# Cross-attention: who empties the ring of PSUM banks, VectorE alone or VectorE and ScalarE

**Profile.** The page is one execution under the profiler, slowest core; times in us unless marked ns, Lnnn a source line. Parts: engine busy times, 40 slices in busy tenths (PEclk is TensorE's granted clock), DMA queues, the critical chain, the costliest instruction groups (busy, mean ns, idle before and its releaser), DMA issues. The chain is left out here.

```text
span 1003.5 us, 22350 instructions
## 1 busy us (share of the span) xinstructions
PE 914.7 (91%) x8720; PEld 452.9 (45%) x8720; DVE 800.5 (80%) x1738; ACT 595.3 (59%) x697; POOL 160.5 (16%) x231
## 2 busy tenths in 40 slices
PE   1748999998389999999999999999999997999998
PEld 1425555555112333333333333333333325888887
DVE  7955677765599999999999999999999924655554
ACT  2414444445305787878878878788788795422221
POOL 8546223333100000000000000000000003200000
PEclk9979999999659999999999999999999996999999
DMA  5371777768752324242323232333233100000000
GB/s 164 126 203 34 245 255 248 254 215 263 186 190 78 65 45 78 46 77 44 78 46 77 57 66 57 66 58 64 58 65 66 18 2 1 1 12 1 10 10 10
DMA packets 55095, 91.36 MB, mean 91 GB/s; under 512 B 8288, under 2 KB 39264, under 8 KB 54616
## 3 DMA queue, kind: packets, MB, share of 16 engines
q1 hardware_dynamic: 55000, 90.04, 34.5%
HBM read 50.46 MB, written 37.98 MB: 88 GB/s over the span
## 5 line engine op out<-in xcount | busy, mean ns | idle before, releaser
L1270 ACT ACTIVATE x_probs<-S 128x1024 f32<-128x1024 f32 (+1 forms) x416 | 423.7, 1025 | 133.3 <-PE S L1197 121.7
L1307 DVE TENSOR_REDUCE x_pmax<-ring 128x1 f32<-128x512 f32 x768 | 476.2, 680 | 22.8 <-PE ring L1146 21.5
L1173 PE MATMUL U<-x_probs,x_v 128*9 128x256 f32 (+1 forms) x3328 | 258.8, 383 | 2.6 <-ACT x_u L1261 0.4
L1146 PE MATMUL ring<-x_k,x_q 51*128 51x512 bf16 x768 | 204.7, 395 | 19.7 <-DMA x_v<-scr_v 11.0
L1197 PE MATMUL S<-x_q,x_k 54*128 54x256 bf16 (+1 forms) x1664 | 165.1, 276 | 0.6 <-ACT x_probs L1270 0.4
L1197 PEld LDWEIGHTS S<-x_q,x_k 54*128 54x128 bf16 (+1 forms) x1664 | 49.0, 96 | 160.2 <-issue 114.5
L1146 PEld LDWEIGHTS ring<-x_k,x_q 51*128 51x128 bf16 x768 | 63.9, 94 | 87.4 <-DVE x_pmax L1307 54.5
L1529 ACT ACTIVATE e_silu<-S 128x512 f32<-128x512 f32 x64 | 38.3, 598 | 100.7 <-PE S L1464 100.7
L794 ACT ACTIVATE s_probs<-S 128x1024 f32<-128x1024 f32 x64 | 51.6, 811 | 77.7 <-PE S L734 76.5
L1173 PEld LDWEIGHTS U<-x_probs,x_v 128*9 128x9 f32 (+1 forms) x3328 | 50.3, 88 | 101.9 <-issue 75.8
L1284 POOL TENSOR_TENSOR x_mparts<-x_nmax,x_zero 128x8 bf16<-128x8 f32 x32 | 6.4, 200 | 511.4 <-DVE x_nmax L1317 511.4
(11 more groups left out here) (175 smaller groups left out, 930.2 us busy)
## 6 DMA issues: line engine op xcount, KB each, us to landing
scr_ks<-c_k SPq DMA_DIRECT2D x48, 400.2 KB, 7.0
x_k<-scr_ks SPq DMA_DIRECT2D x64, 300.2 KB
scr_v<-c_v SPq DMA_DIRECT2D x8, 936.0 KB, 8.0
x_v<-scr_v SPq DMA_DIRECT2D x32, 234.0 KB
c_ctx<-in_ctxT SPq DMA_DIRECT2D x8, 800.5 KB, 6.2
e_wd<-scr_ks_self SPq DMA_DIRECT2D x8, 384.0 KB, 4.2
x_q<-scr_qs SPq DMA_DIRECT2D x64, 48.0 KB
scr_qs_self<-x_k SPq DMA_DIRECT2D x10, 256.0 KB, 3.8
```

Source lines behind the costliest of these rows:

```text
L1146: pe.matmul(ring[r][:], qb[g][rows, j, qt * P:(qt + 1) * P], kb[g][rows, j, RW * c:RW * (c + 1)], start=True, stop=True)\
L1173: mm = pe.matmul(U[32 * t:32 * t + VW, 0:T], vv[g][0:m, kt, t, :], probs[0:m, (g * KT + kt) % 4, par, j * T:(j + 1) * T], start=(kt == 0), ...
L1270: act.activation(probs[0:m, u % 4, :, :], S[0:m, u % 2, :, :], ACT.Exp)\
L1307: dve.tensor_reduce(pmax[i][:, par, TT * j + qt, c:c + 1], ring[r][:], AX.X, ALU.max).then_inc(drained, 1)
```

**Old kernel.**

- median of 3 runs (lowest, highest): 1004.8 us (1004.19, 1006.06)
- profiled execution: time, span: 1005.32 us, 1003.5 us
- busy over the span: TensorE, VectorE, ScalarE, GpSimd: 914.7, 800.5, 595.3, 160.5 us
- busy from 435 to 840 us (405 us of cross-attention): 391.8, 367.4, 328.4, 19.9 us
- TensorE's granted clock there, as a share of full speed: 0.99
- row maximum, 128x512, mean of one: 680 ns, starts 0.61 us apart when back to back
- VectorE copy of the turned maxima (24x128), of turned y (128x256), mean: 202 ns, 414 ns
- ScalarE exponential, copy of U (128x256), mean: 1026 ns, 368 ns
- GpSimd operation on 128x8, mean: 200 ns

**Task.**

```python
x = x + self_attention(layernorm(x))
x = x + xattn(layernorm(x), ctx, ctx, weights, wq, bq, wk, bk, wv, bv, wo, bo)
x = x + experts(layernorm(x))

def xattn(query, key, value, weights, ...):       # B=8, S=256, S2=1601, H=16, DK=8
    Q, K, V = split_heads(query @ wq + bq), split_heads(key @ wk + bk), split_heads(value @ wv + bv)
    scores = einsum('bhqd,bhkd->bhqk', Q, K) / sqrt(DK)
    attn = softmax(scores + log(weights + 1e-20)[:, None, None, :], axis=-1)
    out = einsum('bhqk,bhkd->bhqd', attn, V)
    return merge_heads(out) @ wo + bo
```

**Modification.** ScalarE copies three kinds of ring use out of PSUM: the turned maxima into `mrows`, the turned U into `ub` (the tile that was turned) and the turned y into `yT`. Each copy stands after the exponential of the unit in which TensorE makes that use. GpSimd takes over the normalising from the copy in SBUF, with a power of -1 in place of VectorE's reciprocal. VectorE keeps the row maxima and the output. `drained` counts VectorE's drains, the new `copied` ScalarE's, and a wait names the semaphore and count of the one use that it needs. GpSimd's work on the maxima, a loop before, is unrolled in the order of the ring.

```diff
+def cross_drains():
+    kinds = ["scores"] * XA + ["maxima"] + ["scores"] * EARLY
+    for b in range(B):
+        for g in range(G):
+            for kt in range(KT):
+                kinds += [kind for kind, a in cross_ring(g, kt, b == 0, b == B - 1)]
+    counts, drains = [0, 0], []
+    for kind in kinds + ["sums", "turn", "output"]:
+        i = int(kind in ("maxima", "sums", "turn"))
+        counts[i] += 1
+        drains.append((i, counts[i]))
+    return drains
+def wait_drained(eng, sems, use):
+    i, count = DRAINS[use]
+    eng.wait_ge(sems[i], count)
...
@@ TensorE: scores_rows, turn_maxima @@
-                        pe.wait_ge(drained, use - 2)
+                        wait_drained(pe, both, use - 3)
...
+                def sums(use, r, groups, u):
+                    pe.wait_ge(evac, groups)
+                    wait_drained(pe, both, use - 3)
+                    for t in range(TT):
+                        mm = pe.transpose(ring[r][:, t * P:(t + 1) * P], u[:, t * P:(t + 1) * P], ident[:])
+                    mm.then_inc(filled, 1)
+                def turn(use, r, groups):
+                    pe.wait_ge(normed, groups)
+                    wait_drained(pe, both, use - 3)
+                    for t in range(TT):
+                        mm = pe.transpose(ring[r][:, t * P:(t + 1) * P], y[:, t, :], ident[:])
+                    mm.then_inc(filled, 1)
...
@@ ScalarE @@
+                def copy_out(kind, use, r, g, loads, i):
+                    act.wait_ge(filled, use + 1)
+                    if kind == "maxima":
+                        if loads is not None:
+                            act.wait_ge(m_in[g], loads * 32)
+                        act.copy(mrows[:], ring[r][:].bitcast(BF16)[0:2 * MC, 0:P]).then_inc(copied, 1)
+                    elif kind == "sums":
+                        act.copy(ub[i][:], ring[r][:, 0:T]).then_inc(copied, 1)
+                    else:
+                        act.copy(yT[:].rearrange("p t q -> p (t q)"), ring[r][:, 0:T]).then_inc(copied, 1)
...
                         if kt == 0 and not (first and g == 0):
                             evacuate((g - 1) % G, b * UNITS + u, None if first and g < 3 else b * G + g - 2)
+                        for kind, a in cross_ring(g, kt, first, last):
+                            if kind in ("maxima", "sums", "turn"):
+                                copy_out(kind, use + k, (start_bank(first) + k) % 3, g, b + 1, (g - 1) % 2)
+                            k += 1
...
@@ GpSimd @@
+                def normalise(use, n, g):
+                    part = ub[g % 2][:].rearrange("p (q h c) -> p q h c", q=TT, h=4)
+                    wait_drained(pool, both, use)
+                    pool.tensor_tensor(rec[g % 2][:], part[:, :, :, DK], inverse[:], ALU.pow)\
+                        .then_inc(inverted, 1)
+                    pool.wait_ge(inverted, n + 1)
+                    pool.tensor_tensor(
+                        y[:, :, 4 * DK * g:4 * DK * (g + 1)].rearrange("p q (h d) -> p q h d", h=4),
+                        part[:, :, :, 0:DK], rec[g % 2][:].unsqueeze(3).broadcast_to([P, TT, 4, DK]),
+                        ALU.mult).then_inc(normed, 1)
...
@@ VectorE @@
-                                elif kind == "maxima":
-                                    maxima_out(use + k, r, g, b + 1)
-                                elif kind == "sums":
-                                    pg = (g - 1) % G
-                                    vector_sums(dve, filled, normed, drained, use + k, b * G + g - 1,
-                                                pg, ring[r], rec[pg % 2], y)
-                                elif kind == "turn":
-                                    vector_turn(dve, filled, drained, use + k, a, ring[r], yT)
```

More of the change, by code:

```diff
@@ L1036, in cross_uses, with vector_drains @@
     return sum(len(cross_ring(g, kt, first, last)) for g in range(G) for kt in range(KT))
+def cross_drains():
[10 more added lines that the diff above has]
+    return drains
+DRAINS = cross_drains()
+def wait_drained(eng, sems, use):
+    i, count = DRAINS[use]
+    eng.wait_ge(sems[i], count)
+def vector_drains(uses):
+    return sum(1 for i, count in DRAINS[:uses] if i == 0)
 def over_batches(batch):
@@ L1061, in cross_attention_stage @@
         yT = sb("yT", [D, TT, P])
-        (w_in, set_up, filled, drained, maxed, scored, exped, valued, evac, normed, msplit) = sems(
-            nc, ctx, "x_w_in x_set_up x_ring_filled x_ring_drained x_maxed x_scored x_exped x_valued "
-                     "x_evac x_normed x_msplit")
+        inverse = sb("inverse", [P, TT, 4])
+        (w_in, set_up, filled, drained, copied, maxed, scored, exped, valued, evac, inverted, normed,
+         msplit) = sems(
+            nc, ctx, "x_w_in x_set_up x_ring_filled x_ring_drained x_ring_copied x_maxed x_scored x_exped "
+                     "x_valued x_evac x_inverted x_normed x_msplit")
+        both = (drained, copied)
         m_in = sems(nc, ctx, "x_max_in0 x_max_in1 x_max_in2 x_max_in3")
@@ L1106, in maxima_rows @@
                 def maxima_rows(use, g):
-                    sp.wait_ge(drained, use + 1)
+                    wait_drained(sp, both, use)
                     for par in range(2):
@@ L1162, in turn_maxima, with output @@
                       .then_inc(filled, 1)
+                def sums(use, r, groups, u):
[6 more added lines that the diff above has]
+                    pe.wait_ge(normed, groups)
+                    wait_drained(pe, both, use - 3)
+                    for t in range(TT):
+                        mm = pe.transpose(ring[r][:, t * P:(t + 1) * P], y[:, t, :], ident[:])
+                    mm.then_inc(filled, 1)
+                def output(use, r, turned):
+                    wait_drained(pe, both, turned)
+                    wait_drained(pe, both, use - 3)
+                    for t in range(TT):
+                        mm = pe.matmul(ring[r][:, t * D:(t + 1) * D], yT[:, t, :], wo[:], start=True, stop=True)
+                    mm.then_inc(filled, 1)
                 def values(n, g, kt, groups):
@@ L1233, in batch @@
                                 elif kind == "sums":
-                                    last_sums = use + k
-                                    tensor_sums(pe, filled, evac, drained, use + k, ring[r],
-                                                ub[(g - 1) % 2], b * G + g, ident)
+                                    sums(use + k, r, b * G + g, ub[(g - 1) % 2])
                                 elif kind == "turn":
                                     turned = use + k
-                                    tensor_turn(pe, filled, drained, use + k, last_sums, a, ring[r], y,
-                                                ident)
-                                else:
-                                    tensor_output(pe, filled, drained, use + k, turned, a, ring[r],
-                                                  yT, wo)
+                                    turn(use + k, r, b * G)
+                                else:
+                                    output(use + k, r, turned)
                                 k += 1
@@ L1248, in _ @@
                 values(B * UNITS - 1, G - 1, KT - 1, None)
[L1249 to L1253, removed]
+                sums(AFTER, AFTER % 3, NG, ub[(G - 1) % 2])
+                turn(AFTER + 1, (AFTER + 1) % 3, NG)
+                output(AFTER + 2, (AFTER + 2) % 3, AFTER + 1)
             @block.scalar
@@ L1261, in evacuate @@
                     act.copy(ub[g % 2][:], U[:, 0:T]).then_inc(evac, 1)
+                def copy_out(kind, use, r, g, loads, i):
[8 more added lines that the diff above has]
+                        act.copy(yT[:].rearrange("p t q -> p (t q)"), ring[r][:, 0:T]).then_inc(copied, 1)
+                copy_out("maxima", XA, XA % 3, 0, None, None)
                 def batch(b, first, last):
+                    use, k = base(b, first), 0
                     for u in range(UNITS):
@@ L1273, in batch @@
                             evacuate((g - 1) % G, b * UNITS + u, None if first and g < 3 else b * G + g - 2)
+                        for kind, a in cross_ring(g, kt, first, last):
+                            if kind in ("maxima", "sums", "turn"):
+                                copy_out(kind, use + k, (start_bank(first) + k) % 3, g, b + 1, (g - 1) % 2)
+                            k += 1
                 over_batches(batch)
                 evacuate(G - 1, B * UNITS, NG - 2)
+                copy_out("sums", AFTER, AFTER % 3, 0, None, (G - 1) % 2)
+                copy_out("turn", AFTER + 1, (AFTER + 1) % 3, 0, None, None)
                 norm_scalar_root(act, next_norm, EARLY_TILES)
@@ L1292, in split, with batch @@
                         .then_inc(msplit, 1)
+                def normalise(use, n, g):
[8 more added lines that the diff above has]
+                        ALU.mult).then_inc(normed, 1)
                 pool.memset(zero[:], 0.0).then_inc(set_up, 1)
```

(36 more changed lines are left out.)

**After the run.** Run time went up by 0.56%.

| | before | after |
|---|---|---|
| median, lowest to highest, of 4 runs each | 1005.0 us (1004.19 to 1006.06) | 1011.39 us (1010.92 to 1012.58) |
| ratio, 95% interval | | 1.0056 (1.0037 to 1.0075) |
| profiled execution: time, span | 1005.32 us, 1003.5 us | 1012.58 us, 1010.4 us |
| TensorE's granted clock, mean | 0.955 | 0.953 |

A forecast was written before the change was run, and what follows sets the result against it. VectorE was taken to bound by a little, 1.22 us a unit against TensorE's 1.09. From 1004.8 us, minus 1 in the first batch, plus 1.1 for closing chain and last two groups, gave 1004.9 us, range 1000.5 to 1007.5.

The forecast's parts named there:

- The full groups give nothing: In the steady groups, almost none of VectorE's removed work shows, as TensorE's extra transposes at the same places hold the pace.
- up to 21 us taken off VectorE: Over all groups and batches, at most about 21 us of sums, maxima and turning leaves VectorE; almost none was expected as gain.
- the fill's latency of 0.42 us: At the sums, a TensorE fill is readable 0.42 us after issue, so at 564.07; VectorE was free at 564.01 before.
- The rival of 998 us: If fills become readable a little sooner, VectorE keeps a third of the 21 us: 998 us; any faster result had 0.30.
- A gain of 1 us in the first batch: In the first batch, more scores per unit keep VectorE behind, so its removed work gains 1 us.
- The closing chain, forecast 0.6 us longer: At the last sums, a ScalarE copy (0.37 us), then two GpSimd operations, lengthen TensorE's 0.56 us wait for y by 0.6 us.
- ScalarE's copies in the last two groups, forecast 0.5 us: In the last two groups, where ScalarE runs back to back, its added copies cost some 0.5 us.
- The rival that named the power: GpSimd's power over 1.2 us makes the turn two units later wait: near 1009 us; any slower result had 0.18.

**Why the prediction missed its range.**

The prediction was 1004.9 us, between 1000.5 and 1007.5, most likely no change. Measured were 1011.39 us against 1005.0, and 1010.26 against 1005.52 in a repetition: slower by 0.56% both times.

**The main cause.** The moved work costs time only at the end of the cross-attention, where ScalarE sets the pace and then each operation waits for the one before it. With the last two groups and the closing chain (from the turning of the last U to the final output) handed back to VectorE and all earlier groups left as changed, the kernel took 1006.14 us against 1006.48 us for the kernel before, ratio 0.9998 (0.9989 to 1.0008). By the traces the stretch behind the last full group (one in which VectorE still finds row maxima) grew from 33.71 to 38.02 us: 2.37 us in the closing chain and 1.94 us in the last two groups. The prediction had 0.6 and 0.5 us for them.

**The full groups give nothing: right.** The claim was that of up to 21 us taken off VectorE almost nothing would show, because TensorE's next fill becomes readable no earlier. The full groups took 483.98 us before and 484.01 us after, with VectorE busy 9.6 us less in 367.8 us of them. An operation of 0.41 us put on VectorE in place of each removed normalising left them at 483.77 us; in the kernel before it made them 6.75 us longer. So the fill's latency of 0.42 us, read from one wait of VectorE, was good enough to tell a gain from none. The rival of 998 us, with a third of the 21 us kept, did not come.

**A gain of 1 us in the first batch: wrong, and small.** From the turned maxima in the first group to the output of the first batch it is 385.08 - 318.27 = 66.81 us before and 387.18 - 320.48 = 66.70 us after.

**The closing chain, forecast 0.6 us longer: the step that failed most.** It became 2.37 us longer. The 0.6 us stood for a ScalarE copy and two GpSimd operations, with GpSimd's power priced like its other operations on 8 columns (200 ns). It takes 1636 ns, where VectorE's reciprocal took 196 ns; that alone is 1.44 us. ScalarE's copy (0.37 us) and its handoff come on top. TensorE's wait for the last y rose from 0.56 to 2.55 us, which is 1.99 us of the 2.37. The other 0.38 us lie behind that wait, a term that the prediction did not have: TensorE was granted the lower of its two clocks there (0.50 from 839.5 to 842.5 us), the turning of y took 0.69 us in place of 0.44, and the four matmuls of the output product 1.22 us. In the kernel before these four took 1.03 us (0.60 on average from 834.9 to 836.0 us), and 0.71 us at 1.00 in the two kernels with VectorE back in the closing chain. This part varies, and was 0.14 us in the repetition. With the closing chain alone back on VectorE the kernel took 1007.7 us against 1006.48 us, ratio 1.0012 (0.9999 to 1.0025).

(The Trainium skill, "GPSIMD Engine Reference", section 3 "Performance versus the Vector engine", puts an elementwise sum at about twice VectorE's time. No sum was moved here; the moved product went from 225 to 295 ns, 1.3 times, and the power against the reciprocal is 8 times.)

**ScalarE's copies in the last two groups, forecast 0.5 us: too low.** They cost 1.94 us. I counted the copies' length and not that each stands in ScalarE's order ahead of an exponential that could start. At the sums ScalarE waits 0.49 us for the transposes and then copies, so two exponentials start 1.80 us apart and not 0.90; this happens twice. At the maxima it waits 0.18 us and copies, but most of that is made up later, as twice 0.90 already make 1.80 of the 1.94 us.

**The rival that named the power: right in the duration, wrong in the price.** It said near 1009 us if the power took over 1.2 us, as the turn of y two units later would wait. The power took 1.64 us, and that turn's weight load did wait for y, 0.53 us where before it waited 0.43 us for a row maximum. That is a tenth of a microsecond per batch, and it does not show in the full groups, which took 483.98 us before and 484.01 us after. The loss came from the end of the stage.

With the two terms as measured the sum is 1005.0 + 2.4 + 1.9 + 0.3 (outside the profiled span) = 1009.6 us, a loss of 4.6 us. The medians show a loss of 6.4 us in one comparison and 4.7 us in the repetition. The changed kernel with a harmless operation added on VectorE lost 3.2 us (1009.7 against 1006.48 us, 10 runs). In the traces the rest lies ahead of the full groups, where single executions of kernels with the same code differ by up to 2.7 us (their first group's maxima are turned at 317.81 to 320.48 us). What makes it up isn't shown.

**What to carry to other kernels.**

Work taken off an engine pays only if what it waits for next comes earlier too: follow the chain from the last shared wait to the next one, through both engines, and compare the two ends. A helper engine that is free in the steady stretch is not free at its end, so leave the last rounds with the engine whose path is shortest, and put no operation that waits ahead of one that could run. Price a new operation by its own duration and never by another one of the same shape, above all a power on GpSimd.

**What the runs showed of the hardware.**

GpSimd's power with an exponent of -1 takes 1.64 us on 128 x 8 values, against 0.20 us for its sum and difference of the same shape and 0.20 us for VectorE's reciprocal. One operation on VectorE costs nothing or 0.23 us, by whether 0.4 us of other work stands beside it. ScalarE copies 24 x 128 values out of PSUM in 250 ns, where VectorE took 202 ns, and 128 x 256 in 372 ns, where VectorE took 414 ns. TensorE's four 128 x 128 float32 matmuls of the output product took 0.71 us at a granted clock of 1.00 and 1.22 us at 0.50.
